# Loads issued one stage ahead, final writes awaited one stage later, and GpSimd's bias adds and quotients moved, in a diffusion-transformer block

### What does this kernel compute?

```python
m = silu(cond) @ w_ada + b_ada                       # nine rows of 256 per batch
h = layernorm(x) * (1 + sc_msa) + sh_msa
qkv = roll(h @ w_qkv + b_qkv, -64, axis=1)           # windows of 128 rows, 16 heads
o = softmax(q @ k.T / sqrt(16)) @ v                  # in each window
x = x + (roll(o, 64, axis=1) @ w_so + b_so) * g_msa
h = layernorm(x) * (1 + sc_mca) + sh_mca
q = h @ w_q + b_q;  k, v = split(context @ w_kv + b_kv)
top_s, top_i = top_k(q @ k.T / sqrt(16), 16)
x = x + ((softmax(top_s) @ v[top_i]) @ w_co + b_co) * g_mca
h = layernorm(x) * (1 + sc_mlp) + sh_mlp
a, b = split(h @ w_m1 + b_m1)
x = x + ((silu(a) * b) @ w_m2 + b_m2) * g_mlp
```

### Which lines change?

Buffers of later stages are laid out from the start, some of them on memory that other stages use at other times. With them:

- `load_group` for the first six groups of self-attention is issued within stage 2 (two groups during each of batches 1, 2 and 3); cross-attention's keys and queries of its first four heads are issued within stage 4.
- The waits for the last writes of stage 2 and of stage 4 stand after the start of the next stage, on the sync engine. The other engines wait for `s_begun` in stages 3 and 5.
- The constants of the attention buffers are set by GpSimd in stage 1.
- GpSimd's `add_bias` of the first output moves from groups 12 to 15 to groups 10, 11, 12 and 14; that of the second moves from stage 4 to the end of stage 5. The third batch's quotient moves from the start of stage 4 to the end of stage 3, and the last batch's to a later place in stage 4.

```diff
+        spareb = spare[:, :].bitcast(BF16)
+        Pt = [spareb[:, k * PARTS * L:(k + 1) * PARTS * L].rearrange("p (a l) -> p a l", l=L) for k in range(NPT)]
+        s_kparted, s_qparted = ([sem(top, f"s_{n}{k}") for k in range(NPT)] for n in ("kparted", "qparted"))
+        SLOTS = 4
+        KX = [sbuf(top, f"KX{k}", [P, LC], BF16) for k in range(SLOTS)]
+        VX = [sbuf(top, f"VX{k}", [P, NK, 2 * HD]) for k in range(SLOTS)]
+        s_lx = [sem(top, f"s_lx{k}") for k in range(SLOTS)]
+        QX = [sbuf(top, f"QX{k}", [P, L], BF16) for k in range(SLOTS)]
+        mid = top.enter_context(ExitStack())
+        PRODUCTS = KC * -(-NK // 4) + 2 * KC
+        NS = 6
+        GB = HEADS // G
+        ROWS_AT = 2 * GB
+        BIAS_AT = (ROWS_AT + 2, ROWS_AT + 3, ROWS_AT + 4, ROWS_AT + 6)
+        queries = sbuf(mid, "queries", [P, NS * G * L], BF16)
+        Q = [queries[:, k * G * L:(k + 1) * G * L] for k in range(NS)]
+        keys = sbuf(mid, "keys", [P, NS * G * L], BF16)
+        K = [keys[:, k * G * L:(k + 1) * G * L] for k in range(NS)]
+        V = [sbuf(mid, f"V{k}", [P, G, NT * HD]) for k in range(NS)]
+        VO = [sbuf(mid, f"VO{k}", [P, G * NT, 2 * HD]) for k in range(NS)]
...
+        s_ld = [sem(mid, f"s_ld{k}") for k in range(NS)]
+        s_set, s_vsd = (sem(mid, n) for n in ("s_set", "s_vsd"))
+        CONSTANTS = 2 * NS + 2 * SLOTS
+
+        def load_group(sp, g, k):
+            for dst, src in ((K[k], ks_d), (Q[k], qs_d)):
+                sp.dma_start(dst[0:KROWS, :].rearrange("r (u l) -> r u l", l=L),
+                             src[g * G * HD:(g + 1) * G * HD, :, :].rearrange("(u d) c l -> (d c) u l", d=HD)
+                             ).then_inc(s_ld[k], 16)
+            sp.dma_start(V[k][:, :, :], vs_d[bass.ds(g * G, G), :, :].rearrange("u p n -> p u n")
+                         ).then_inc(s_ld[k], 16)
...
         with ExitStack() as s:
-            wa = sbuf(s, "wa", [P, KC, NMOD * P])
...
+            wa = queries[:, 0:2 * KC * NMOD * P].bitcast(F32).rearrange("p (k n) -> p k n", k=KC)
...
+            rows = keys[0:B, 2 * NMOD * P:4 * NMOD * P].bitcast(F32)
...
+                pool.wait_ge(s_id, at(4))
+                constants = ([VO[k][:, :, HD:2 * HD] for k in range(NS)] +
+                             [VX[k][:, :, HD:2 * HD] for k in range(SLOTS)])
+                for n, ap in enumerate(constants):
+                    nc.gpsimd.memset(ap, 1.0).then_inc(s_set, 1)
+                for n in range(NS + SLOTS):
+                    pool.wait_ge(s_set, at(NS + SLOTS + n))
+                    nc.gpsimd.memset((K + KX)[n][KROWS:P, :], -1.0).then_inc(s_set, 1)
+                pool.wait_ge(s_set, at(CONSTANTS))
...
             @block.sync
             def _(sp):
+                def groups_during(b):
+
+                    return range(2 * (b - 1), min(2 * b, NS)) if b else range(0)
+
                 def body(b, more):
                     if more:
                         sp.wait_ge(s_turned, at(JC * (b + 1)))
                         sp.sem_inc(s_held, 1)
                         load_context(sp, b + 1, cs, s_c)
+                    if b:
+                        done = 1 if b < B - 1 else 2
+                        for k in range(NPT):
+                            sp.wait_ge(f["parted"][k], at(16 * PARTS * -(-(J * done - k) // NPT)))
+                        sp.wait_ge(s_vsd, at(16 * done))
+                    for n in groups_during(b)[0:1]:
+                        load_group(sp, n, n)
                     for j in range(JC):
                         split_sync(sp, f, b, J, j, width[j], kc_d, j % KC, (j // KC) * GT * P, context_rows)
                     sp.wait_ge(s_vc, at(NV * b + NK))
                     sp.sem_inc(s_held, 1)
                     sp.dma_start(vc_d[bass.ds(b * HEADS, HEADS), :, :].rearrange("h p n -> p h n"),
                                  vhc[:, :, :, :].rearrange("p h w d -> p h (w d)")).then_inc(s_vcd, 16)
+                    for n in groups_during(b)[1:2]:
+                        load_group(sp, n, n)
                     for j in range(JC, J):
                         split_sync_six(sp, f, b, J, j, qs_d if isq[j] else ks_d, j % KC, isq[j])
                     sp.wait_ge(s_vc, at(NV * (b + 1)))
@@ -510,10 +589,7 @@
                 set_to_one(sp)
                 sp.sem_inc(s_begun, 1)
                 batches(sp, body)
-                for k in range(NPT):
-                    sp.wait_ge(f["parted"][k], at(16 * PARTS * B * J // NPT))
                 sp.wait_ge(s_vcd, at(16 * B))
-                sp.wait_ge(s_vsd, at(16 * B))
 
...
+        def load_queries(sp, u, k):
+            for c, m, a in combinations(True):
+                sp.dma_start(QX[k][c * HD:(c + m) * HD, :], qc_d[a:a + m, bass.ds(u * HD, HD), :]
+                             ).then_inc(s_lx[k], 16)
...
                 set_to_one(sp)
-
-                def load(g, k):
-                    for dst, src in ((K[k], ks_d), (Q[k], qs_d)):
-                        sp.dma_start(dst[0:KROWS, :].rearrange("r (u l) -> r u l", l=L),
-                                     src[g * G * HD:(g + 1) * G * HD, :, :].rearrange("(u d) c l -> (d c) u l", d=HD)
-                                     ).then_inc(s_ld[k], 16)
-                    sp.dma_start(V[k][:, :, :], vs_d[bass.ds(g * G, G), :, :].rearrange("u p n -> p u n")
-                                 ).then_inc(s_ld[k], 16)
+                sp.sem_inc(s_begun, 1)
 
                 def body(g, k, i, left):
                     b = g // GB - 1
@@ -732,7 +773,7 @@
                         sp.wait_ge(s_b, at(G * (g + 1)))
                         sp.wait_ge(s_vo, at(g + 1))
                         sp.sem_inc(s_held, 1)
-                        load(g + NS, k)
+                        load_group(sp, g + NS, k)
                     if g % GB == 0 and g:
                         for y in range(2):
                             sp.wait_ge(s_st[y], at(16 * (GB // 2) * (b + 1)))
@@ -748,17 +789,16 @@
                         store_inverses(sp, b)
                     if g % GB == 2 and g > GB:
                         fetch_inverses(sp, b)
-                    if 2 * GB <= g < 3 * GB:
-                        load_keys(sp, g - 2 * GB, g - 2 * GB)
-
-                for k in range(NS):
-                    load(k, k)
+
+                sp.wait_ge(s_vsd, at(16 * B))
                 for z, w, v, r in ((0, w_so, b_qkv[2 * C:3 * C], b_so), (1, w_co, b_kv[C:2 * C], b_co)):
                     sp.dma_start(wo[z][:, :, :], w.rearrange("(k p) n -> p k n", p=P)).then_inc(s_wo, 16)
                     sp.dma_start(bv[z][:, :], column(v), allow_slow_non_contiguous=True).then_inc(s_wo, 16)
                     sp.dma_start(bo[z][:, :], row(r)).then_inc(s_wo, 16)
                 sp.dma_start(wq[:, :, :], w_q.rearrange("(k p) n -> p k n", p=P)).then_inc(s_wq, 16)
                 sp.dma_start(bq[:, :], column(b_q), allow_slow_non_contiguous=True).then_inc(s_wq, 16)
+                for k in range(NPT):
+                    sp.wait_ge(s_kparted[k], at(16 * PARTS * B * PRODUCTS // NPT))
                 groups(sp, body)
                 for y in range(2):
                     sp.wait_ge(s_st[y], at(16 * NG // 2))
@@ -786,32 +826,18 @@
 
                 def body(g, k, i, left):
                     front(g, k, i, left)
-                    if g < NS - 2:
-                        pool.wait_ge(s_chain, at(4 * (g + 1)))
-                        nc.gpsimd.memset(K[g + 2][KROWS:P, :], -1.0).then_inc(s_kset, 1)
-                        pool.wait_ge(s_kset, at(g + 1))
-                    if GB <= g < 2 * GB:
-                        n = g - GB
-                        nc.gpsimd.memset(VX[n][:, :, HD:2 * HD], 1.0).then_inc(s_minus, 1)
-                        pool.wait_ge(s_minus, at(2 * n + 1))
-                        nc.gpsimd.memset(KX[n][KROWS:P, :], -1.0).then_inc(s_minus, 1)
-                        pool.wait_ge(s_minus, at(2 * n + 2))
                     if g % GB == 1 and g >= 2 * GB:
                         quotient(g // GB - 2)
-                    if g >= 3 * GB:
+                    if g in BIAS_AT:
                         pool.wait_ge(s_br, at(2))
-                        add_bias(pool, gb, g - 3 * GB, 0)
-
-                for k in range(NS):
-                    nc.gpsimd.memset(VO[k][:, :, HD:2 * HD], 1.0).then_inc(s_vone, 1)
+                        add_bias(pool, gb, BIAS_AT.index(g), 0)
+
+                pool.wait_ge(s_begun, 2)
                 groups(pool, body)
-                pool.wait_ge(s_minus, at(2 * SLOTS))
+                quotient(B - 2)
...
                     set_to_one(sp)
+                    sp.sem_inc(s_begun, 1)
 
                     def load(u, k):
-                        load_queries(u, k)
+                        load_queries(sp, u, k)
                         load_keys(sp, u, k)
-
-                    def load_queries(u, k):
-                        for c, m, a in combinations(True):
```

(129 more changed lines are left out.)

43 lines of the change are left out of this document (9 added, 34 removed).

### Where does the old version spend its time?

One profiled execution on the slowest core, in us unless ns is written; L12 is line 12 of the kernel. 1 busy time (PEld: TensorE's weight loads), 2 busy tenths in 40 slices (PEclk: granted clock), 3 DMA queues, 4 the chain that ended last, 5 costly groups with the idle time before them and its releaser, 6 DMA issues. The chain is left out here.

```text
span 1598.8 us, 34463 instructions
## 1 busy us (share of the span) xinstructions
PE 1332.2 (83%) x10454; PEld 734.2 (46%) x10454; DVE 1226.4 (77%) x6059; ACT 1018.6 (64%) x1489; POOL 1036.6 (65%) x996
## 2 busy tenths in 40 slices
PE   6999947556388888888888888888888888789998
PEld 2666636444144444444444444444444444446665
DVE  1677746548699999999999999999999999443232
ACT  1233414321389999999999899999999999411111
POOL 0233434425488898888898889899889888452310
PEclk8999959887589999999999999999999999899999
DMA  6478699621312212222222422221222221032000
GB/s 186 144 223 251 224 230 241 165 86 52 116 23 58 58 46 57 60 47 53 64 52 65 111 53 50 61 60 47 55 61 50 55 60 47 34 122 79 14 14 14
DMA packets 228976, 139.47 MB, mean 87 GB/s; under 512 B 146711, under 2 KB 200093, under 8 KB 228253
## 3 DMA queue, kind: packets, MB, share of 16 engines
q1 hardware_dynamic: 228766, 137.07, 32.0%
HBM read 79.22 MB, written 57.81 MB: 86 GB/s over the span
## 5 line engine op out<-in xcount | busy, mean ns | idle before, releaser
L1158 DVE MAX8 cand<-S 128x8 f32<-128x101 f32 (+1 forms) x4096 | 760.9, 247 | 18.1 <-DVEq L1218 8.7
L1286 ACT ACTIVATE W<-psB 128x512 f32<-128x512 f32 (+1 forms) x832 | 468.5, 641 | 72.4 <-PE psB L1359 70.8
L1117 POOL TENSOR_SCALAR N<-S,next 128x1601 bf16<-128x1601 f32 x256 | 411.3, 1607 | 44.9 <-DVE next L1179 22.5
L1121 POOL TENSOR_SCALAR N<-N 128x1601 bf16<-128x1601 bf16 x256 | 390.3, 1525 | 49.5 <-POOL N L1117 38.6
L1268 ACT COPY S<-psS 128x1601 f32<-128x1601 f32 x256 | 390.2, 1524 | 39.4 <-PE psS L1334 28.5
L1356 PE MATMUL psB<-Q,KX 99*128 99x512 bf16 (+1 forms) x832 | 320.9, 386 | 31.6 <-POOL N L1121 23.0
L1359 PE MATMUL psB<-negbig,N 128*128 128x128 bf16 (+1 forms) x3328 | 323.8, 219 | 0.0
L1334 PE MATMUL psS<-KX,Q 96*128 96x512 bf16 (+1 forms) x1024 | 223.6, 342 | 110.3 <-ACT S L1268 96.1
L1359 PEld LDWEIGHTS psB<-negbig,N 128*128 128x128 bf16 (+1 forms) x3328 | 260.1, 99 | 99.7 <-issue 1.6
L1372 PE MATMUL psO<-W,VX 128*32 128x512 f32 x1536 | 205.5, 607 | 0.7 <-ACT W L1286 0.7
L1334 PEld LDWEIGHTS psS<-KX,Q 96*128 96x128 bf16 x1024 | 85.0, 99 | 200.9 <-ACT S L1268 119.1
(11 more groups left out here) (130 smaller groups left out, 1667.0 us busy)
## 6 DMA issues: line engine op xcount, KB each, us to landing
oc_d<-OL SPq DMA_DIRECT2D x64, 256.0 KB, 6.4
KX<-kc_d SPq DMA_DIRECT2D x64, 150.1 KB
kc_d<-Pt SPq DMA_DIRECT2D x72, 128.0 KB, 2.2
vc_d<-vhc SPq DMA_DIRECT2D x4, 1664.0 KB, 6.9
VX<-vc_d SPq DMA_DIRECT2D x64, 104.0 KB
KX<-kc_d SPq DMA_DIRECT2D x64, 100.1 KB
cs<-in_ctx_dram SPq DMA_DIRECT2D x4, 1536.0 KB
K<-ks_d SPq DMA_DIRECT2D x16, 384.0 KB, 6.4
```

The lines of the kernel that those rows point to most:

```text
L1117: nc.gpsimd.tensor_scalar(N[r][w][:, 0:LC], S[r][w][:, 0:LC], -1.0, next8[r][:, w, 7:8], ALU.mult, ALU.add).then_inc(s_half, 1)
L1121: nc.gpsimd.tensor_scalar(N[r][w][:, 0:LC], N[r][w][:, 0:LC], FAR, 0.0, ALU.min, ALU.max).then_inc(s_pick, 1)
L1158: run = nc.vector.max(cand[:, w, 8 * c:8 * c + 8], S[r][w][:, c * RUN:min(LC, (c + 1) * RUN)])
L1286: nc.scalar.activation(W[0:rows[kt], slot(k, kt), :], psB[bank(k, j)][0:rows[kt], :], ACT.Exp).then_inc(s_e, 1)
```

### How long did it take before?

| | |
|---|---|
| median time of 3 executions | 1597.48 us (1597.39 to 1598.0) |
| the profiled execution: its own time, and its span | 1600.63 us, 1598.8 us |
| busy: TensorE, VectorE, ScalarE, GpSimd | 1332.2, 1226.4, 1018.6, 1036.6 us |
| stage 2 begins | 42.2 us |
| stage 3 begins, its first matmul | 209.3 us, 217.8 us |
| stage 4 begins | 337.5 us |
| stage 5 begins, its first matmul | 410.4 us, 415.8 us |
| mean granted TensorE clock | 0.95 of full speed |

### What happened to the run time?

Faster: a run takes 0.96% less time than it did.

The changed kernel takes 1583.59 us (median of 4, 1580.54 to 1584.11) against 1597.49 us (median of 4, 1597.39 to 1598.0): a ratio of 0.9904, 95% interval 0.9887 to 0.9921, or 13.9 us less.

The account below looks back on a forecast made before the run. The prediction took the time to be bounded by turn-overs between stages and GpSimd's place in the chain, not by one full engine. Savings of 10 + 9 + 6 + 3 - 4 = 24 us gave 1573 us, between 1561 and 1584.

Parts of the forecast that it names:

- The loads ahead, 10 us won at the start of self-attention: Start of self-attention: with loads made in stage 2 and the landing awaited later, scores start near 207.5, about 10 us saved.
- Stage 2, 4 us lost: Stage 2: 1.8 MB more per batch brings DMA's share near 0.95; VectorE waits for freed split buffers, minus 4 us.
- Self-attention, 9 us won: Within self-attention: six loads and the keys leave the DMA queue, two bias adds leave the last groups, 9 us saved.
- Stage 4, 6 us won: Stage 4: VectorE's normalization takes 5.90 us beside GpSimd, 1.4 alone; bias adds leave, 6 us saved over four batches.
- Cross-attention's start, 3 us won: Cross-attention's first matmul: its queries' load is issued ahead of the last batch's writes, saving 3 of some 5 us.
- Two costs taken for nothing, 3.0 us: End of stage 5: bias adds, 12.4 us, lie behind GpSimd's last work and beside TensorE's tail, counted as nothing.

### Why was the prediction right in its sign and range, and which terms were off?

The forecast was 1573 us, between 1561 and 1584, from a sum of 24 us: 10 at the start of self-attention, 9 within it, 6 in stage 4, 3 at the start of cross-attention, less 4 in stage 2. The kernel took 1583.59 us (ratio 0.9904), so the direction was right and the time lies at the very edge of the range. That it lies inside is in part luck: the forecast put self-attention 4.2 us too low and the cost of stage 2 5.1 us too low, and the two nearly cancel.

The main cause of the gain is that three things left the places where the critical chain ran through GpSimd and the one DMA queue. They are the keys of the first cross heads, out of self-attention's queue; GpSimd's bias adds of the second output, out of stage 4; and its bias adds of the first output, out of the last groups. With all three put back and the loads ahead kept, the kernel took 1599.49 us, a ratio of 0.9997 (0.9976 to 1.0017) to the kernel before: no gain is left. With the three kept, and only the loads ahead and the late wait for stage 2's writes undone, it took 1583.55 us: the whole gain is there. How the gain divides among the three is less sure. Put back alone they cost 5.2, 4.9 and 0.0 us by medians, less than the 15.9 us of all three, and executions spread by several us.

- **The loads ahead, 10 us won at the start of self-attention.** This term had the right size (11.1 us from stage 2's last split to the first scores) and the wrong worth. With the six groups loaded at the stage's start again the kernel took 1583.55 us, the same: stage 2's last split came 9.7 us earlier, the first scores 10.2 us later after it, and self-attention was 3.8 us longer.
- **Stage 2, 4 us lost.** This is the term that was mis-sized: it measured 9.1 us. The forecast added the bytes and took a DMA share below 1 for slack with a few small waits. But it matters what stands in the queue in front of what. In batches 1 and 2 a group's load of 0.9 MB stood with the next context load (1.6 MB) in front of the split writes. VectorE waited 5.2 and 6.6 us at a stretch for a free split buffer, and those batches took 43.9 and 43.6 us for 39.1 and 39.0. Batch 3, which has two groups to load and no context, took 34.2 for 34.1. A second part is TensorE's clock, which the forecast did not have. The mean granted clock of the two batches fell from 1.00 to 0.92 and 0.96, after TensorE had stood idle behind those waits. In an execution of the same program up to there, with longest waits of 5.0 and 5.1 us and a clock of 0.96 and 1.00, the batches took 42.2 and 41.9 us. Of the 3.4 us between the two executions 1.7 are in those waits, so the rest, some 2 us, goes with the clock; that is an estimate from these two traces. With the first group's load put behind the writes batch 1 was short again (39.2 us), and batch 2 took 44.6: its context load was then the one that met the backlog. So both the place and the bytes count. The Trainium skill, in "DMA: Bandwidth & Descriptors", section "Queues, rings and completion order", says that on each DMA engine descriptors are consumed in ring order. The moved load agrees with it: the batch whose writes no longer had it in front was short again.
- **Self-attention, 9 us won.** It measured 13.2 us. Of these 7.3 came between the two quotients, where GpSimd's wait for the inverses fell from 11.2 to 3.8 us. With the keys loaded there again it was 9.3 us, and the stage 7.2 us longer. About 4.6 came behind the second quotient, where two bias adds of 3.1 us no longer stood in the chain; put back, that stretch was 4.8 us longer, though the median did not show it. The granted clock of the stretch goes with it: 0.68 before, 1.00 after, 0.84 with the adds put back. The rest, 1.2 us, came before the first quotient.
- **Stage 4, 6 us won.** It measured 6.2 us. The mechanism was right and larger than it seemed: with the bias adds put back the stage took 72.4 us, 9.1 more, and the kernel 1588.49. Four scale instructions of VectorE took 1.38 us alone, and 3.88 us beside a GpSimd add of 2.34 us. Also the subtraction in the splits, which has two inputs in SBUF, took 0.69 us alone and 1.52 beside GpSimd's of 1.27 us. The Trainium skill, in "GPSIMD Engine Reference", section "Specifications", says that GpSimd's SBUF interfaces are shared with VectorE, and that it contends with VectorE's two-port modes and with instructions of two SBUF inputs. The trace agrees for two SBUF inputs with the subtraction. The scale instructions got longer too, but no run here shows in which mode they ran.
- **Cross-attention's start, 3 us won.** It measured 1.5 us.
- **Two costs taken for nothing, 3.0 us.** The third quotient at the end of self-attention waits for inverses that land after the last product, and the turn-over there got 2.0 us longer. The bias adds at the end of cross-attention, said to lie beside TensorE's tail, end after it, and that turn-over got 1.0 us longer; with them back in stage 4 it was 1.0 us shorter again. The quotient was not tried by itself, so its 2.0 us are argued from the trace.

By traces the sum is 20.0 us, by medians 13.9. The difference is in which executions were profiled (1600.63 before, 1580.54 after). A part of such spread goes with TensorE's granted clock. Stage 2 with the loads ahead in it ended between 207.3 and 211.6 us for one and the same program up to there. Where it ended first, the clock in batches 1 and 2 was 0.96 and 1.00, where it ended last, 0.92 and 0.96. Why the clock differed between executions stays open.

### What carries over to other kernels?

Before a load is moved a stage ahead, look at what stands in the same queue there and who waits for the writes behind it: here 11.1 us won at a turn-over were worth nothing that the medians show, since 9.1 us were lost in the stage that took the bytes in. A wait that lets TensorE stand idle can cost more than its own length, since the granted clock fell behind it and four matmuls took 3.60 us for 1.94. Look first for transfers and helper-engine work that nobody needs yet in a stage where the chain runs through that queue or that engine; moving those out gave the whole gain. And work on a helper engine is not free for the critical one where it only seems to fill idle time: beside one GpSimd add of 2.34 us VectorE's scale instructions took 2.5 us longer.

### What did the hardware show that was not expected?

Issuing one transfer from the sync engine took 0.4 to 0.6 us for many, and several us for some that stood behind others: 6.27 us for the large part of a context load behind two group loads, against 2.22 us before the change. And the first quotient of self-attention did not simply follow the start of that stage. With the first scores at 213.7 instead of 215.7 us it was at 277.35 instead of 277.83. This goes with TensorE's clock. In all eight profiled executions the granted clock was 0.50 in the first 12 us of the stage; over its first 60 us it was 0.87 or 0.88 in four of them, with 59.9 to 62.1 us from the first scores to that quotient, and 0.82 or 0.83 in the other four, with 63.3 to 63.9 us.
